# Expert groups of 3, six times 4, 3 and 2 images, and the first norm's rows made on ScalarE

**Trace summary.** How to read it: one execution, slowest core, us unless ns; L and a number is a source line. 1 busy time by engine, 2 the same in 40 slices (tenths; PEclk the granted TensorE clock), 3 DMA queues, 4 the chain that set the end, 5 groups by cost and what they waited for, 6 DMA issues and landing times. The chain is left out here.

```text
span 1839.2 us, 38673 instructions
## 1 busy us (share of the span) xinstructions
PE 1636.7 (89%) x15178; PEld 1268.3 (69%) x15178; DVE 1306.5 (71%) x3459; ACT 828.5 (45%) x1566; POOL 775.2 (42%) x598
## 2 busy tenths in 40 slices
PE   3886777669999999999999999999999999899997
PEld 2553666557777677777777777777777777666676
DVE  4788788796678667876687667866787558755432
ACT  1230444344554445543455445444554444455454
POOL 0101322125443655335443654365534543376464
PEclk9998889799999999999999999999999999999999
DMA  9887598759877988787877877798878884466685
GB/s 135 166 181 133 80 217 188 147 149 179 175 172 158 191 178 167 162 172 150 180 150 146 184 178 171 161 190 180 167 160 172 163 158 139 114 181 182 163 244 146
DMA packets 215471, 304.65 MB, mean 166 GB/s; under 512 B 60643, under 2 KB 189883, under 8 KB 196859
## 3 DMA queue, kind: packets, MB, share of 16 engines
q1 hardware_dynamic: 139186, 123.86, 39.7%
q10 hardware_dynamic: 20552, 135.65, 21.9%
q0 software_dynamic: 55552, 42.68, 14.7%
HBM read 242.52 MB, written 59.41 MB: 164 GB/s over the span
## 5 line engine op out<-in xcount | busy, mean ns | idle before, releaser
L914 PE MATMUL pf<-xin,wr 128*128 128x324 f16 (+1 forms) x3456 | 481.1, 288 | 41.6 <-ACT h1f L1062 34.3
L1601 POOL DMA_INDIRECT out_dram<-y,slout x200 | 356.1, 1781 | 361.2 <-ACT y L1090 247.2
L936 PE MATMUL pf<-h,wr 128*128 128x324 f16 (+1 forms) x3456 | 453.4, 287 | 0.0
L914 PEld LDWEIGHTS pf<-xin,wr 128*128 128x128 f16 x3456 | 309.8, 98 | 170.9 <-ACT h1f L1062 44.7
L936 PEld LDWEIGHTS pf<-h,wr 128*128 128x128 f16 x3456 | 314.7, 98 | 107.7 <-issue 0.5
L1586 POOL DMA_INDIRECT xg<-x_split,idx x256 | 276.9, 1081 | 213.8 <-DVE idx L1415 125.0
L1062 ACT ACTIVATE h1f<-pf,wsc 128x324 f32<-128x324 f32 (+1 forms) x576 | 279.5, 497 | 177.4 <-PE pf L914 166.1
L1445 DVE SCALAR_TENSOR_TENSOR h<-h1f,wsc,h 128x648 f16<-128x648 f32 (+1 forms) x288 | 251.4, 883 | 82.1 <-ACT h L1070 77.9
L1079 ACT COPY yT<-pf 128x324 f32<-128x324 f32 (+1 forms) x144 | 57.2, 399 | 322.5 <-PE pf L936 322.5
L671 PE MATMUL pa<-we,xt 128*98 128x256 f32 x768 | 175.0, 385 | 0.0
L671 PEld LDWEIGHTS pa<-we,xt 128*98 128x98 f32 x768 | 165.9, 245 | 1.6
(11 more groups left out here) (166 smaller groups left out, 2198.8 us busy)
## 6 DMA issues: line engine op xcount, KB each, us to landing
wr<-w_split ACTq DMA_DIRECT2D x128, 1024.0 KB, 6.7
xt<-in_x_dram SPq DMA_DIRECT2D x160, 196.0 KB
xt<-in_x_dram SPq DMA_DIRECT2D x96, 189.0 KB
w_split<-wr SPq DMA_DIRECT2D x16, 1024.0 KB, 5.9
raw<-in_L_ffn_w_dram SPq DMA_DIRECT2D x24, 512.0 KB, 9.5
xe<-in_x_dram SPq DMA_DIRECT2D x32, 196.0 KB
out_dram<-h SPq DMA_DIRECT2D x32, 196.0 KB
x_split<-xhl SPq DMA_DIRECT2D x32, 196.0 KB
```

What stands on the lines that cost most here:

```text
L914: last = pe.matmul(pf[:, m % 2, 0:n], wr[:, e % 2, 0, wp, o:o + P], xin[:, e % 2, hf, xp, 0:n], start=k == 0, stop=k == 5)
L936: last = pe.matmul(pf[:, 2 + dh, 0:n], wr[:, e % 2, 1, wp, o:o + P], hidden(e)[:, hp, f, :], start=k == 0, stop=k == 3 * FO - 1)
L1601: pool.indirect_dma_start(out=out_rows, out_offset=bass.IndirectOffsetOnAxis(ap=slout[0:n, g % 2, e % NE, c:c + 1], axis=0), in_=y[0:n, e ...
```

**Timings so far.**

- time, median of 3: 1842.83 us
- profiled execution, its own time: 1840.96 us
- span of the profile: 1839.2 us
- TensorE matmul (PE) busy: 1636.7 us, 89%
- TensorE weight load (PEld) busy: 1268.3 us, 69%
- VectorE (DVE) busy: 1306.5 us, 71%
- ScalarE (ACT) busy: 828.5 us, 45%
- GpSimd (POOL) busy: 775.2 us, 42%
- granted TensorE clock, mean: 0.972

**Task.**

```python
def _layernorm(x, axis=-1, eps=1e-05):
    m = jnp.mean(x, axis=axis, keepdims=True)
    v = jnp.var(x, axis=axis, keepdims=True)
    return (x - m) / jnp.sqrt(v + eps)
...
        # token embedding: x (32, 3, 224, 224), W_embed (768, 256)
        patches = raw_pixels.reshape(B, C, NP_SIDE, PATCH, NP_SIDE, PATCH)
        patches = patches.transpose(0, 2, 4, 1, 3, 5).reshape(B, NUM_PATCHES, PATCH_DIM)
        x = jnp.einsum('bnd,de->bne', patches, W_embed) + b_embed
        return x + pos_embed
...
            # attention: 8 heads of 32
            q = jnp.einsum('bshd,hde->bshe', xh, Wq)
            k = jnp.einsum('bshd,hde->bshe', xh, Wk)
            v = jnp.einsum('bshd,hde->bshe', xh, Wv)
            D = _decay_mask(S, _gammas())
            scores = jnp.einsum('bnhd,bmhd->bhnm', q, k) * D[None]
            ret = jnp.einsum('bhnm,bmhd->bnhd', scores, v)
            mu = jnp.mean(ret, axis=-1, keepdims=True)
            var = jnp.var(ret, axis=-1, keepdims=True)
            ret = (ret - mu) * jax.lax.rsqrt(var + EPS)
            ret = ret.reshape(B, S, HIDDEN) * gn_w + gn_b
            gated = x @ W1
            out = gated * jax.nn.sigmoid(gated) + ret
            return out @ W2
...
        # experts: 8 of 256 -> 1024 -> 256; each takes k = 81 tokens of an image
        scores = jnp.einsum('ntd,ed->nte', x, gate_w)
        probs = jax.nn.softmax(scores, axis=-1)
        g, m = jax.lax.top_k(probs.transpose(0, 2, 1), k)
        xin = x[batch_idx, m]
        h = jnp.einsum('nekd,edf->nekf', xin, w1)
        h = jax.nn.gelu(h, approximate=False)
        h = jnp.einsum('nekf,efd->nekd', h, w2)
        out_tok = g[..., None] * h
        out = jnp.zeros((n, t, d), dtype=x.dtype).at[batch_idx, m].add(out_tok)
        return out
    h = _L0_tok_ref(x, L0_tok_W_embed, L0_tok_b_embed, L0_tok_pos_embed)
    h = jnp.concatenate([h, txt], axis=1)        # 196 patches + 128 text rows = 324
    h = h + _L0_attn_ref(_layernorm(h, axis=-1), L0_attn_Wq, L0_attn_Wk, L0_attn_Wv, L0_attn_W1, L0_attn_W2, L0_attn_gn_w, L0_attn_gn_b)
    h = h + _L0_ffn_ref(_layernorm(h, axis=-1), L0_ffn_gate_w, L0_ffn_w1, L0_ffn_w2)
```

**Patch.** The groups of 2, 4, 4, 4, 4, 4, 4, 4 and 2 images become 3, 4, 4, 4, 4, 4, 4, 3 and 2. The normalised rows of the first norm, h x rs - mean x rs, are made by three ScalarE activations with a scale and a bias (`nb1`, one small VectorE operation) instead of by three VectorE operations; this is how the second norm's rows are made already. ScalarE does them at the step `norm1` of the common list. Some buffers are placed anew: the gathered rows `xg` share the memory of `xe`, the fourth raw weight buffer has a place of its own instead of the part of `h1` that a group of 2 leaves unused, and `mean_of` and `small` share that of `sc`.

```diff
--- before.py
+++ after.py
@@ -46,7 +46,7 @@
 FO = FF // P
 CAP = 2 * S // NE
 PAD = CAP + 1
-SIZES = (2, 4, 4, 4, 4, 4, 4, 4, 2)
+SIZES = (3, 4, 4, 4, 4, 4, 4, 3, 2)
 NG = len(SIZES)
 G = max(SIZES)
 FIRST = tuple(sum(SIZES[:g]) for g in range(NG + 1))
@@ -385,17 +385,20 @@
         wv = sb("wv", [P, DH, P])
         w2g = sb("w2g", [P, DH, D + NE])
         undo = sb("undo", [P, 4])
-        small = sb("small", [NSMALL, P])
         gn = sb("gn", [P, 2, DH])
         gateT = sb("gateT", [P, DH, NE])
         gate16 = sb("gate16", [P, DH, 2, NE], F16)
-        mean_of = sb("mean_of", [P, P])
         unq, unw, ung, unth = (undo[:, k:k + 1] for k in range(4))
         wsc = sb("wsc", [P, NE, 3])
 
 
         xt = sb("xt", [P, SIDE, WPIX])
         xe = sb("xe", [P, SIDE, WPIX])
+
+
+
+        xg = xe[:, :, :].rearrange("p a w -> p (a w)").bitcast(F16)[:, 0:2 * G * 2 * D]\
+            .rearrange("p (e s d) -> p e s d", e=2, s=G)
         h = sb("h", [P, 2, 3, D])
         h2 = sb("h2", [P, 2, 3, D])
         st = sb("st", [P, 3, 6])
@@ -425,6 +428,7 @@
         mv2 = sb("mv2", [P, 3, 2])
         va2 = sb("va2", [P, 3])
         rs2 = sb("rs2", [P, 3])
+        nb1 = sb("nb1", [P, 3])
         nb2 = sb("nb2", [P, 3])
         xs = sb("xs", [P, 3, D])
         std = sb("std", [P, 3])
@@ -453,19 +457,13 @@
         gs = sb("gs", [P, 2, NE, NC])
         y = sb("y", [P, 2, NC, D])
 
-        xg = sb("xg", [P, 2, G, 2 * D], F16)
         xin = sb("xin", [P, 2, DH, 2, SL], F16)
         wr = sb("wr", [P, 2, 2, 2, WH], F16)
         yT = sb("yT", [P, DH, SL])
         h1f = sb("h1f", [P, NH, 2, SL])
         h1 = sb("h1", [P, 2, 2, FO, SL], F16)
-        raw3 = sb("raw3", [P, 3, WH])
-
-
-
-        holes = h1[:, :, :, :, :].rearrange("p e k f n -> p e (k f n)").bitcast(F32)
-        raw = [raw3[:, k, :].rearrange("p (a b) -> p a b", a=2) for k in range(3)]
-        raw.append(holes[:, :, FO * SL // 2:FO * SL // 2 + WH // 2])
+        raw4 = sb("raw4", [P, 4, WH])
+        raw = [raw4[:, k, :].rearrange("p (a b) -> p a b", a=2) for k in range(4)]
 
         def half_of(n, k):
 
@@ -484,7 +482,8 @@
             .rearrange("p (k h n) -> p k h n", k=NR, h=DH)
 
 
-        wT, w2T = sc[:, 0, 0:2 * DH, :], sc[:, 1, 0:2 * DH, :]
+        wT, w2T, mean_of = sc[:, 0, 0:2 * DH, :], sc[:, 1, 0:2 * DH, :], sc[:, 2, 0, :]
+        small = sc[0:NSMALL, 2, 1, :]
         aam, aamr, apw, apinv, ascale = (sb("attn_" + n, [P, 3]) for n in ("am", "amr", "pw", "pinv", "scale"))
         am = sb("am", [P, 2, 4])
         amr = sb("amr", [P, 4])
@@ -523,7 +522,7 @@
         (M_EMB, M_XT, M_Q, M_G, M_ST, M_SA, M_SB, M_RET, M_ROW, M_RT, M_W2, M_NEAR) = mm
         m_wT, c_wT, m_fold = sem("mm_wT"), sem("c_wT"), sem("mm_fold")
         c_gate, m_w2T, c_w2T, m_w2G, c_w2G = (sem(n) for n in ("c_gate", "mm_w2T", "c_w2T", "mm_w2gate", "c_w2gate"))
-        c_h, c_st, c_mv, c_rs, c_xh = (sem("c_" + n) for n in ("h", "st", "mv", "rs", "xh"))
+        c_h, c_st, c_mv, c_rs, c_nb1, c_xh = (sem("c_" + n) for n in ("h", "st", "mv", "rs", "nb1", "xh"))
         c_xThi, c_xT, c_q, c_k, c_rT, c_kt, c_th, c_s2, c_s2b, c_state = (
             sem("c_" + n) for n in ("xT_hi", "xT", "q", "k", "rT", "kt", "th", "s2", "s2b", "state"))
         c_scA, c_scB, c_sq, c_ss, c_rg, c_rn, c_oT, c_h2 = (
@@ -1040,6 +1039,13 @@
                         act.wait_ge(M_ROW, 2 * i + 2)
                         act.square(sq[:, 2, :], pa[:, 3, 0:D]).then_inc(c_sq, 1)
 
+                def first_norm(i):
+                    act.wait_ge(c_nb1, i + 1)
+                    for c in range(3):
+                        last = act.activation(xh[:, c, :], h[:, i % 2, c, :], ACT.Identity, bias=nb1[:, c:c + 1],
+                                              scale=rs[:, c:c + 1])
+                    last.then_inc(c_xh, 1)
+
                 def leading_rows(i):
 
                     act.wait_ge(c_nb2, i + 1)
@@ -1101,6 +1107,8 @@
                         late = step[1]
                     elif step[0] == "attn":
                         attention(*step[1:])
+                    elif step[0] == "norm1":
+                        first_norm(step[1])
                     elif step[0] == "mm1":
                         first(*step[1:])
                     elif step[0] == "mm2" and step[2:] == (DH - 1, 1):
@@ -1156,13 +1164,6 @@
                     dve.wait_ge(done, n + 8)
                     dve.scalar_tensor_tensor(r, t, 2.25 * gain, r, ALU.add, ALU.mult).then_inc(done, 1)
                     dve.wait_ge(done, n + 9)
-
-                def normalise(src, means, scale, out_, done):
-
-                    for c in range(3):
-                        last = dve.tensor_scalar(out_[:, c, :], src[:, c, :], means[:, c, 0:1], scale[:, c:c + 1],
-                                                 ALU.subtract, ALU.mult)
-                    last.then_inc(done, 1)
 
                 def scale_weights():
 
@@ -1320,8 +1321,11 @@
 
                 def first_norm(i):
                     dve.wait_ge(c_mv, i + 1)
+                    if i:
+                        dve.wait_ge(c_xh, i)
                     inverse_root(mv[:, :, 1], va[:, :], rt[:, 0:3], rs[:, :], 1.0, 1.0, 9 * i, c_rs)
-                    normalise(h[:, i % 2, :, :], mv, rs, xh, c_xh)
+                    dve.scalar_tensor_tensor(nb1[:, :], mv[:, :, 0], -1.0, rs[:, :], ALU.mult, ALU.mult)\
+                        .then_inc(c_nb1, 1)
 
                 def post(i):
                     dve.wait_ge(M_W2, i + 1)
```

**After the run.** The kernel now needs 4.3% more time.

The kernel became slower: 1926.51 us, the median of 6 runs (1919.24 to 1930.07), against 1843.69 us before in the same measurements (6 runs, 1840.8 to 1848.28). The ratio is 1.0434, with a 95% interval of 1.0415 to 1.0454. The profiled execution took 1919.24 us, its span is 1917.4 us, 78.2 us longer than before.

What follows compares the result with a forecast made beforehand. TensorE was taken to bound the steady stretch (192.15 of 200 us busy), VectorE to be fullest beside the first group's experts. The terms 36 - 19 - 30 + 6 + 3 - 2 = -6 gave 1837 us, range 1822 to 1853.

Steps and rivals of the forecast that it cites:

- ScalarE's blocking: Interleaved images: ScalarE waits in order for the new bias and holds back gelus; with VectorE's gain -6 to +6, likeliest -2 us.
- VectorE's relief: Images after the opening: VectorE gets 1.2 us an image back, counted in the same likeliest -2 us.
- its rival: Interleaved images: blocked ScalarE delays gelus, TensorE loses 0.7 us on each of 27, 1858 us; chance of slower 0.25.
- The group terms: Opening, first group, second last window and tail: new group sizes give +36, +6, -19 and -30 us.
- one more image in the opening: Opening: interleaving with expert work starts one image later, +36 us.
- the larger first group: First group's experts: +28 us on TensorE, falling where TensorE idles, and VectorE's wider splits and copies; counted +6 us.
- one image fewer in the second last window: Second last window: three images instead of four beside the experts, an image worth 18 to 19 us; -19 us.
- the smaller group in the tail: Tail, bound by TensorE only: last but one group has three images instead of four, cheaper matmuls and fewer gathers; -30 us.
- The images of the opening: Exposed images: the norm's rows take 0.5 us longer on ScalarE plus a hand-over; +3 us.

**Why the prediction was wrong.**

**The main cause.** The change makes ScalarE wait, at the step of the first norm and before it makes the normalised rows, for a bias that VectorE computes at the end of a chain of small operations, and two gelus stand behind it in ScalarE's order that TensorE needs at once. At one such step ScalarE stood 2.93 us, worked 1.58 us on the rows, and TensorE stood 3.42 us; over the kernel its transposes of gathered rows waited 67.5 us for gelus instead of 10.7. With the same activations moved only in ScalarE's own order, behind these gelus, the kernel took 1839.57 us instead of 1926.51: 86.9 us back, which is the whole loss of 83 and a little more, as the new groups gain some. With the rows moved to ScalarE but the groups as before, it took 1945.96 us against 1845.32.

**The step that failed: ScalarE's blocking was put into the sum at -2 us, together with VectorE's relief, and at 0.7 us an image at its strongest.** The forecast had the mechanism, but gave it next to nothing in the sum and 19 us in its rival. It is the term that was mis-sized: 86.9 us over the 27 images beside expert work are 3.2 us an image. Two things were left out. First, the length of the wait: the forecast named a block for the bias and then for 1.76 us of work, and gave the first part no length, but the wait is longer than the work. When the kernel before was only made to wait there, with no work at all, it took 1898.94 us against 1846.08, +53; when it was given the work without the wait, 1854.32 against 1844.88, +9; with both, +101. Second, the reader of the gelu: two groups of matmuls stand between the norm step and the transposes, 1.82 us in the trace of before, and then the transposes need the first of the two gelus. That gelu ran from 903.33 to 903.86 us and the transposes began at 904.01: a block could hide only in these 0.15 us and in the 0.86 us in which ScalarE stood idle ahead of that gelu.

**The clock was left out.** Behind such stalls the granted clock fell: to 0.66 in the 5 us from 930 on, and to 0.50 to 0.72 behind 13 of the 15 stalls of over 3 us between 420 and 1600 us. Against the run with the rows behind the gelus, which does the same work, the profiled span of the change is 85.0 us longer, 55.6 of it TensorE's idle time and 29.4 its busy time. The 29.4 are nearly all in the mix, which comes right behind the stalls and took 124.7 us instead of 96.7. So about two thirds of the loss are waiting and one third is the clock. That split is read from the two traces; the runs tested the sum of both.

**The group terms: the sum nearly right, each part a few us off.** The forecast was +36 for one more image in the opening, +6 for the larger first group and -19 for one image fewer in the second last window, so +23 at the end of attention, and -30 for the smaller group in the tail: -7. With the new groups and buffers alone, and the rows on VectorE as before, the kernel took 1835.56 us against 1845.32, so -9.8. Expert work began 33.4 us later, the last image's mix was 13.7 us later where the forecast has 23, and the last gather 10.0 us earlier, so the tail gave 23.7 us where the forecast has 30. The middle gave more and the tail less than forecast, and that the two errors cancel is luck. A matmul of 243 columns cost 0.115 us, against 0.113 forecast.

**The relief of VectorE, 1.2 us an image, was counted within the same -2 us.** It brought nothing that can be seen: with the new groups and the rows on ScalarE behind the gelus the ratio is 0.9959 (0.9937 to 0.998), with the new groups and the rows on VectorE 0.9939 (0.9911 to 0.9966).

**The images of the opening, where ScalarE's longer rows have nothing beside them, were put at +3.** The rows' activation takes 586 ns against 409 on VectorE, as forecast. What this costs there was not measured by itself; the medians of the two runs just named differ by 4.0 us (1839.57 and 1835.56), and that holds this term and the relief together.

**What to carry to other kernels.**

Before work is moved to an engine because it has idle time, look at its order at that place: what does the moved work wait for, and whose input stands behind it. A wait in an in-order queue costs everyone behind it, though the engine looks idle, and work set behind that wait costs more than the same work alone (here 9 us alone, and 48 us on top of the wait's 53 when it stood behind the wait). The same move can be harmless a few steps later in the same engine's order, as it was here. And where TensorE takes up a result a fraction of a microsecond after it is ready, look for the idle time ahead of that result: here ScalarE's idle time of 0.86 us ahead of the gelu hid three added copies of constant data (1.02 us, no loss), what went further beyond it TensorE waited for, and behind the long stalls the clock came on top.

**What was not expected of the hardware.**

With the change, TensorE stalled for 3.4 to 4.9 us in three of four images, and this brought its clock down again and again, though TensorE was 88 to 94% busy in every 200 us between 420 and 1620: behind 13 of 15 such stalls the granted clock of the next 5 us was 0.50 to 0.72. Shorter stalls did it too, but less often. Where ScalarE of the kernel before was only made to wait, they were 3.2 and 1.8 us long between 420 and 1600 us; behind the 3.2 us the clock of the next 5 us fell in 4 of 5 cases, behind the 1.8 us in 3 of 10. The granted clock of the profiled span was 0.959 with the change, 0.958 with the wait alone and 0.976 with the rows moved behind the gelus. With the same work as the rows added without a wait, whose stalls were 0.4 us, it had a median of 0.968 over its runs, against 0.970 of the kernel before beside it.

A ScalarE activation with a bias and a scale for each partition took 588 ns for 96 x 256 elements, a copy of the same shape 403 ns, from constant data both:

```profile
L1109 ACT ACTIVATE xe<-we x96: 584/588/602, 25.5 to 1555.5; 96x256 f32<-96x256 f32 x96
```

The Trainium skill states in "ScalarE: Activation LUTs", section "What ACT_TABLE_LOAD costs", 186 ns and 0.833 ns an element with immediates, and about 93 ns more for each operand that is given for each partition. An estimate by these figures is 399 ns and 585 ns at 256 elements; the traces, with 403 and 588, agree.
